# Decoder layer on eight cores: first loads on a second queue, x by column halves, value bias added to the cross columns, new orders

## The diff under test

- xT1, xT0 and ctx0 are issued by ScalarE's queue, as its first steps; the rest stays with SyncE, in another order (wq_s first, wk_s behind wv_c, mask and bv).
- x comes by halves of its 256 columns, each with the tokens of all four batches; a projection waits for both.
- The mask comes in one transfer that repeats it, not in two.
- VectorE sets the ones ahead of the query stack.
- `bias_out`, `bias_copy` and `bv_rep` are gone. The four `cross_oT` steps (copy of the turned attention output from PSUM) move from ScalarE to VectorE and add bv there; `x2_base` adds bo alone.
- All five lists, and the banks and buffers in them, are new.

```diff
 PE_TABLE = """
-k_self.0:2 q_self.0:3 q_self.1:5 k_self.1:4 v_self.0:3 v_ctx.0:01 self_max.0.1:45 self_max.1.1:23 self_max.0.0:01
-self_max.1.0:45 any_keys.0:7 k_ctx.0:23 self_max_row.0:0 k_ctx.1:45 self_max.2.1:01 self_max.3.0:23 self_scores.0.0:01
+q_self.0:0 k_self.0:4 q_self.1:3 k_self.1:5 v_ctx.0:23 self_max.1.0:45 self_max.0.1:01 v_self.0:2 self_max.1.1:01
+self_max.0.0:45 k_ctx.0:23 self_max_row.0:7 self_max.3.1:01 k_ctx.1:45 self_max.2.1:01 self_max.2.0:23 any_keys.0:7
...
 ACT_TABLE = """
-k_hi.0 q_hi.0 ctx_hi.0 q_hi.1 w_hi.wv_c w_hi.wk_c k_hi.1 v_copy.0 vc_copy.0 ctx_hi.1 kx_hi.0 kx_32.0 kx_hi.1 kx_32.1
+load.xT1 load.xT0 load.ctx0 w_hi.wv_c q_hi.0 ctx_hi.0 w_hi.wk_c k_hi.0 q_hi.1 k_hi.1 vc_copy.0 v_copy.0 ctx_hi.1
...
 DVE_TABLE = """
-qset_s.0 ones_set.0 k_lo.0 q_lo.0 w_lo.wv_c bv_rep.0 mask_prep.0 q_lo.1 k_lo.1 w_lo.wk_c smax_red.0.1 smax_red.1.1
+spare.0 ones_set.0 qset_s.0 qset.3 q_lo.0 w_lo.wv_c k_lo.0 q_lo.1 w_lo.wk_c k_lo.1 vs_ones.0 mask_prep.0 smax_red.1.0
...
 SP_TABLE = """
-load.wk_s load.xT0 load.mask load.wq_s load.ctx0 load.xT1 load.wv_c load.bv load.wv_s load.wk_c k_stack.0.1
-k_stack.0.2 k_stack.0.0 q_stack.0.2 q_stack.0.0 q_stack.0.1 load.ctx1 k_stack.1.1 q_stack.1.2 q_stack.1.1 load.bk
-load.wo_s k_stack.1.0 k_stack.1.2 q_stack.1.0 load.bq load.ctx2 srow_dma.0.0 srow_dma.0.1 load.x load.wq_c load.w_up
+load.wq_s load.wv_c load.mask load.bv load.wk_s load.bk load.wk_c load.ctx1 load.wv_s q_stack.0.0 q_stack.0.1
+q_stack.0.2 k_stack.0.0 k_stack.0.1 k_stack.0.2 load.ctx2 q_stack.1.1 q_stack.1.2 k_stack.1.0 q_stack.1.0 k_stack.1.2
+load.bq k_stack.1.1 load.w_up srow_dma.0.0 srow_dma.0.1 load.x load.wo_s srow_dma.1.1 srow_dma.1.0 k_cstack.0.2
...
         def load(q, name):
...
-                       "w_up": (w_raw[0][:], w_up), "w_down": (w_raw[1][:], w_down)}
-            for p in range(2):
-                cols = slice(p * JOINT * TOK, (p + 1) * JOINT * TOK)
-                sources[f"xT{p}"] = (xT_sb[:, :, cols], xT[:, :, cols])
+                       "w_up": (w_raw[0][:], w_up), "w_down": (w_raw[1][:], w_down),
+                       "mask": (mask_u8[:], mask[None].to_broadcast([SIDES, BATCH, CTX]))}
+            for k in range(HALVES):
+                sources[f"xT{k}"] = (xT_sb[:, k, :], xT[:, k, :])
...
             def x2_base(b, _):
-                pool.wait_ge(*dve_n("bias_copy"))
+                pool.wait_ge(loaded["bo_loaded"], 16)
...
-            def bv_rep(_, __):
+            def cross_oT(b, _):
+                if b >= 2:
+                    dve.wait_ge(*pe_n("cross_out", b - 2))
                 dve.wait_ge(loaded["bv_loaded"], 16)
-                dve.tensor_copy(bv_cols[:], bv_sb[:, :, None].to_broadcast([128, HALVES, TOK])).then_inc(dve_done["bv_rep"], 1)
-
-            def bias_copy(_, __):
-                dve.wait_ge(loaded["bo_loaded"], 16)
-                dve.wait_ge(*pe_n("bias_out"))
-                dve.tensor_tensor(bo_sb[0:TOK, :], bank("bias_out")[0:TOK, 0:DIM], bo_sb[0:TOK, :], ALU.add).then_inc(dve_done["bias_copy"], 1)
+                dve.wait_ge(*pe_n("cross_norm_turn", b))
+                dve.tensor_tensor(oT["cross"][b % 2][:], halves(bank("cross_norm_turn", b)),
+                                  bv_sb[:, :, None].to_broadcast([128, HALVES, TOK]), ALU.add).then_inc(dve_done["cross_oT"], 1)
...
             def self_project(p, name, step):
                 dst = start(step, p)
                 pe.wait_ge(loaded[f"{name}_loaded"], 16)
-                pe.wait_ge(loaded[f"xT{p}_loaded"], 16)
+                for k in range(HALVES):
+                    pe.wait_ge(loaded[f"xT{k}_loaded"], 16)
...
-            def bias_out(_, __):
-                pe.wait_ge(*dve_n("bv_rep"))
-                project_out(("bias_out",), "wo_c", bv_cols)
```

More of the change, by code:

```diff
@@ new lines @@
+self_max.0.0:45 k_ctx.0:23 self_max_row.0:7 self_max.3.1:01 k_ctx.1:45 self_max.2.1:01 self_max.2.0:23 any_keys.0:7
+self_scores.0.0:01 self_scores.0.1:45 self_max.3.0:23 self_scores.1.0:01 self_values.0.0 self_values.0.1
+self_max_row.1:1 self_scores.1.1:23 self_turn.0:5 v_self.1:0 self_norm_turn.0:4 self_values.1.0 self_values.1.1
+self_scores.2.0:45 self_scores.3.0:23 self_scores.2.1:01 self_out.0:7 self_values.2.0 self_values.2.1
+self_scores.3.1:01 self_turn.1:5 self_values.3.0 self_turn.2:2 self_norm_turn.1:4 x1_turn.0:7 self_values.3.1
@@ new lines @@
+q_cross.0:2 self_norm_turn.2:3 self_out.1:4 self_turn.3:2 k_ctx.2:01 self_out.2:5 x1_turn.1:3 self_norm_turn.3:2
+cross_max.0.1:45 q_cross.1:7 cross_max.0.7:01 cross_max.0.3:45 v_ctx.1:23 cross_max.0.0:45 cross_max.0.4:01
+self_out.3:7 x1_turn.2:3 cross_max.0.2:01 q_cross.2:7 cross_max.0.5:45 cross_max.0.6:23 v_ctx.2:01 cross_max_row.0:3
+cross_max.1.5:45 cross_max.1.3:23 k_ctx.3:01 cross_max.1.0:45 cross_max.1.6:23 w_sum.0:7 cross_scores.0.0:45 w_sum.1:7
+cross_max.1.4:01 cross_scores.0.1:23 cross_max.1.7:45 cross_values.0.0 cross_max.1.2:01 cross_scores.0.2:23
@@ new lines @@
+cross_max.1.1:45 cross_values.0.1 cross_scores.0.3:01 cross_max.2.5:23 cross_values.0.2 cross_scores.0.4:45
+cross_max_row.1:7 cross_max.2.2:01 x1_turn.3:2 cross_values.0.3 cross_max.2.6:45 cross_scores.0.5:23 cross_max.2.0:01
+q_cross.3:7 cross_max.2.7:45 cross_max.2.4:23 cross_values.0.4 cross_values.0.5 cross_scores.1.0:45 cross_max.2.1:01
+cross_turn.0:7 cross_max.2.3:23 cross_scores.1.1:45 cross_scores.1.2:01 cross_values.1.0 cross_max_row.2:2
+cross_scores.1.3:45 cross_values.1.1 cross_norm_turn.0:7 cross_scores.1.4:23 cross_scores.1.5:01 cross_max.3.0:45
@@ new lines @@
+cross_values.1.2 cross_values.1.3 cross_max.3.2:23 cross_values.1.4 cross_values.1.5 cross_max.3.4:01
+cross_scores.2.0:45 cross_max.3.6:23 cross_out.0:7 cross_max.3.7:45 cross_scores.2.1:01 cross_values.2.0
+cross_max.3.3:23 cross_scores.2.2:45 cross_max.3.1:01 cross_turn.1:7 cross_scores.2.3:23 cross_max.3.5:45
+cross_values.2.1 cross_values.2.2 cross_scores.2.4:01 cross_max_row.3:5 v_ctx.3:23 cross_scores.2.5:01
+cross_norm_turn.1:4 cross_values.2.3 cross_values.2.4 cross_values.2.5 cross_scores.3.0:01 cross_scores.3.1:45
@@ L79 @@
+cross_scores.3.2:23 cross_out.1:7 cross_turn.2:0 cross_scores.3.3:23 cross_values.3.0 cross_scores.3.4:45
+cross_scores.3.5:01 cross_norm_turn.2:7 cross_values.3.1 cross_values.3.2 cross_values.3.3 cross_values.3.4
+cross_values.3.5 ffn_in.0:4 cross_out.2:2 cross_turn.3:7 ffn_in.1:5 up.0.1:4 up.0.0:1 cross_norm_turn.3:0 up.1.0:5
+cross_out.3:7 up.1.1:2 ffn_in.2:4 gram.0:0 down.0:1 up.2.1:2 ffn_in.3:7 up.2.0:0 gram.1:5 up.3.0:2 up.3.1:0 down.1:5
+gram.2:1 gram.3:4 down.3:5 down.2:3
 """
 ACT_TABLE = """
-k_hi.0 q_hi.0 ctx_hi.0 q_hi.1 w_hi.wv_c w_hi.wk_c k_hi.1 v_copy.0 vc_copy.0 ctx_hi.1 kx_hi.0 kx_32.0 kx_hi.1 kx_32.1
@@ L92 @@
-xn_scale.3 gelu.2.0 gelu.2.1 xnT_hi.3 h_hi.2.1 h_hi.2.0 gelu.3.0 h_hi.3.0 gelu.3.1 h_hi.3.1
+load.xT1 load.xT0 load.ctx0 w_hi.wv_c q_hi.0 ctx_hi.0 w_hi.wk_c k_hi.0 q_hi.1 k_hi.1 vc_copy.0 v_copy.0 ctx_hi.1
+kx_hi.0 ctx_hi.2 kx_32.0 kx_hi.1 kx_32.1 self_exp.0.0:0 self_exp.0.1:3 self_exp.1.0:1 self_attn_copy.0 self_exp.1.1:2
+wsign.0 self_oT.0 v_copy.1 self_attn_copy.1 self_exp.2.0:2 self_exp.2.1:0 self_exp.3.0:3 self_attn_copy.2
+self_exp.3.1:1 self_norm.0 x1T_copy.0 self_oT.1 self_attn_copy.3 qx_32.0 qx_hi.0 self_oT.2 wabs.0 self_norm.1 kx_hi.2
@@ new lines @@
+x1T_copy.1 kx_32.2 self_oT.3 qx_32.1 qx_hi.1 self_norm.2 vc_copy.1 ctx_hi.3 x1T_copy.2 wsign.1 wabs.1 vc_copy.2
+qx_32.2 qx_hi.2 kx_hi.3 kx_32.3 cross_exp.0.0:0 cross_exp.0.1:4 self_norm.3 cross_exp.0.2:0 cross_exp.0.3:4
+cross_exp.0.4:2 x1T_copy.3 cross_exp.0.5:3 qx_32.3 qx_hi.3 cross_attn_copy.0 cross_exp.1.0:0 cross_exp.1.1:2
+cross_exp.1.2:3 cross_exp.1.3:0 cross_exp.1.4:1 cross_exp.1.5:3 cross_attn_copy.1 cross_exp.2.0:3 cross_exp.2.1:0
+cross_exp.2.2:3 cross_exp.2.3:1 cross_exp.2.4:0 cross_exp.2.5:3 vc_copy.3 cross_attn_copy.2 cross_exp.3.0:1
@@ L93 @@
+cross_exp.3.2:2 cross_exp.3.1:4 cross_exp.3.3:0 cross_exp.3.4:1 cross_exp.3.5:4 xn_scale.0 xn_scale.1
+cross_attn_copy.3 xnT_hi.0 gelu_table.0 xnT_hi.1 gelu.0.1 h_hi.0.1 gelu.0.0 h_hi.0.0 xn_scale.2 gelu.1.0 gelu.1.1
+h_hi.1.1 xnT_hi.2 h_hi.1.0 xn_scale.3 xnT_hi.3 gelu.2.1 gelu.2.0 h_hi.2.0 h_hi.2.1 gelu.3.0 gelu.3.1 h_hi.3.1 h_hi.3.0
 """
 DVE_TABLE = """
-qset_s.0 ones_set.0 k_lo.0 q_lo.0 w_lo.wv_c bv_rep.0 mask_prep.0 q_lo.1 k_lo.1 w_lo.wk_c smax_red.0.1 smax_red.1.1
-smax_red.1.0 smax_red.0.0 srow_hi.0 srow_lo.0 smax_red.2.1 smax_red.3.0 vs_ones.0 query_table.0 smax_red.3.1
@@ L112 @@
-ffn_stats.1 h_lo.3.1 ffn_aggr.1 hden.2 hr.2 ffn_veps.1 ffn_resid.2 gdiag.3 ffn_stats.2 ffn_norm.1 ffn_norm.0 hden.3
-ffn_aggr.2 hr.3 ffn_veps.2 ffn_resid.3 ffn_stats.3 ffn_aggr.3 ffn_veps.3 ffn_norm.2 ffn_norm.3
+spare.0 ones_set.0 qset_s.0 qset.3 q_lo.0 w_lo.wv_c k_lo.0 q_lo.1 w_lo.wk_c k_lo.1 vs_ones.0 mask_prep.0 smax_red.1.0
+smax_red.0.1 smax_red.0.0 smax_red.1.1 srow_hi.0 srow_lo.0 smax_red.3.1 smax_red.2.1 query_table.0 smax_red.2.0
+smax_red.3.0 srow_hi.1 srow_lo.1 self_recip.0 self_o_norm.0 self_resid.0 self_stats.0 self_aggr.0 self_veps.0
```

(53 more changed lines are left out.)

66 lines of the change are left out of this document (7 added, 59 removed).

## The program it belongs to

```python
def layer(x, ctx, mask):                       # x (32,100,256), ctx (32,361,256), mask (32,361)
    x = layernorm(x + self_attention(x))       # 16 heads of 16, no bias, full 100 x 100
    x = layernorm(x + cross_attention(x, ctx, mask))
    x = layernorm(x + ffn(x))
def cross_attention(q, kv, mask):
    qm, km, vm = heads(q @ Wq.T + bq), heads(kv @ Wk.T + bk), heads(kv @ Wv.T + bv)
    scores = where(mask, qm @ km.T / 4, -1e8)
    return merge(softmax(scores) @ vm) @ Wo.T + bo
def ternary_linear(x, w):                      # used twice in ffn, gelu (exact) between
    alpha = mean(abs(w))
    w_q = sign(w) * (abs(w) > 0.5 * alpha)
    return (x / (rms(x) + 1e-8)) @ w_q.T
```

## Baseline

| | us |
|---|---|
| median of 2 runs | 120.69 (120.32 to 121.07) |
| profiled execution | 121.57 |
| span of its slowest core | 119.7 |
| spans of the eight cores | 116.6 to 119.7 |
| busy: TensorE / VectorE / ScalarE / GpSimd | 105.1 / 81.6 / 76.5 / 36.0 |

### Profiler output for the unedited kernel

The page is one execution under the profiler, slowest core; times in us unless marked ns, Lnnn a source line. Parts: engine busy times, 40 slices in busy tenths (PEclk is TensorE's granted clock), DMA queues, the critical chain, the costliest instruction groups (busy, mean ns, idle before and its releaser), DMA issues.

```text
span 119.7 us, 3702 instructions; the slowest of 8 cores (116.6 to 119.7 us)
## 1 busy us (share of the span) xinstructions
PE 105.1 (88%) x1446; PEld 81.5 (68%) x1446; DVE 81.6 (68%) x205; ACT 76.5 (64%) x137; POOL 36.0 (30%) x45
## 2 busy tenths in 40 slices
PE   0997989759999989999989999999999999999920
PEld 0986876347776757767655666666876898999910
DVE  5012679175616961899869889799975885958971
ACT  4014651877356889988987677863799999385000
POOL 7944105000074356276038114000030302410640
PEclk9999999995589999999998699999999999999999
DMA  2899758959516702664041024000000000000022
GB/s 67 163 220 328 161 193 140 158 112 287 207 61 182 275 2 54 197 239 138 30 151 29 0 69 162 19 5 0 7 1 5 0 5 0 0 11 0 8 68 68
DMA packets 9556, 11.45 MB, mean 96 GB/s; under 512 B 3170, under 2 KB 7746, under 8 KB 9282
## 3 DMA queue, kind: packets, MB, share of 16 engines
q1 hardware_dynamic: 9538, 11.20, 34.1%
HBM read 6.63 MB, written 0.41 MB: 59 GB/s over the span
## 4 chain that ended last, share of the span: by engine, by line
PE 51%; DVE 14%; ACT 11%; DMA 9%; SPq 5%; issue 5%; POOL 1%; POOLq 1%; DVEq 0%; ACTq 0%
PE psum L902 26%; PE psum L1020 9%; DMA xT_sb<-in_xT 5%; DVE nmax_c L709 4%; PE psum L1004 4%; DMA arena<-q_parts 4%; PE psum L969 4%; PE psum L1049 3%; PE psum L1044 2%; SPq L345 2%; ACT qx L583 2%; SPq L349 2%; ACT w_raw L605 2%; ACT kx L504 2%; ACT kx_parts L504 1%
## 5 line engine op out<-in xcount | busy, mean ns | idle before, releaser
L709 DVE TENSOR_REDUCE nmax_c<-psum 100x2 f32<-100x722 f32 x32 | 27.6, 903 | 2.7 <-PE psum L969 2.6
L538 ACT ACTIVATE prob<-psum 128x800 f32<-128x800 f32 (+2 forms) x32 | 25.7, 838 | 4.6 <-PE psum L1004 3.6
L420 POOL TENSOR_TENSOR ctx_parts<-ctx_sb,ctx_parts 128x722 f16<-128x722 f32 x4 | 6.2, 1556 | 24.0 <-ACT ctx_parts L499 24.0
L1020 PE MATMUL psum<-prob,v_c 128*32 128x100 f32 (+1 forms) x384 | 12.5, 263 | 0.0
L441 POOL TENSOR_TENSOR power_cross<-mv_cross,exponents 100x2 f32<-100x2 f32 x4 | 3.5, 881 | 26.5 <-DVE mv_cross L786 26.5
L703 DVE TENSOR_REDUCE nmax_s<-psum 100x8 f32<-100x800 f32 x8 | 7.5, 984 | 4.8 <-PE psum L960 4.8
L969 PE MATMUL psum<-kst_c,qst_c 64*100 64x361 f16 x64 | 10.0, 351 | 0.8 <-DVE nmax_c L709 0.4
L1020 PEld LDWEIGHTS psum<-prob,v_c 128*32 128x32 f32 (+1 forms) x384 | 8.6, 113 | 2.2 <-issue 1.1
L902 PE MATMUL psum<-wv_c_parts,ctx_parts 128*128 128x256 f16 (+1 forms) x72 | 8.5, 273 | 0.0
L1004 PE MATMUL psum<-qst_c,kst_c 64*128 64x100 f16 (+1 forms) x192 | 8.4, 215 | 0.1
L902 PE MATMUL psum<-ctx_parts,wk_c_parts 128*128 128x361 f16 x48 | 8.0, 317 | 0.2 <-DVE nmax_s L703 0.2
(11 more groups left out here) (137 smaller groups left out, 220.5 us busy)
## 6 DMA issues: line engine op xcount, KB each, us to landing
kst_c<-kx_parts SPq DMA_DIRECT2D x12, 180.5 KB
ctx_sb<-in_ctxT SPq DMA_DIRECT2D x4, 361.0 KB, 4.8
w_raw<-in_w_up SPq DMA_DIRECT2D x1, 1024.0 KB, 9.0
w_raw<-in_w_down SPq DMA_DIRECT2D x1, 1024.0 KB, 7.8
arena<-k_parts SPq DMA_DIRECT2D x6, 100.0 KB, 3.3
arena<-q_parts SPq DMA_DIRECT2D x6, 100.0 KB, 2.3
qst_c<-qx_parts SPq DMA_DIRECT2D x12, 50.0 KB, 1.9
xT_sb<-in_xT SPq DMA_DIRECT2D x2, 200.0 KB, 5.7
```

What stands on the lines that cost most here:

```text
L420: pool.tensor_tensor(ctx_parts[b % 2][:, 1], ctx_sb[b % CBUFS][:], ctx_parts[b % 2][:, 0], ALU.subtract)\
L538: act.activation(prob[of_prob[0]][0:keys, :, :], pair(f"{step}_scores", b, u)[0:keys, :, 0:QUAD * TOK], ACT.Exp)\
L709: dve.tensor_reduce(nmax_c[b][:, :, j], pair("cross_max", b, j)[0:TOK, :, 0:CTX], AX.X, ALU.max, negate=True)\
L1020: last = pe.matmul(attn[rows, quad, 0:TOK], v_of(8 * half + 2 * quad + e), probs[0:keys, e, m * TOK:(m + 1) * TOK], start=first and m < HA ...
```

## On the chip

The edit cost 2.6% of the run time.

The changed kernel took 124.84 us (median of 11 executions, 123.54 to 133.99), the kernel before 121.13 us beside it (10 executions). The ratio is 1.026, 95% interval 1.022 to 1.031: slower by 2.6%, some 3.1 us.

The account below looks back on a forecast made before the run. The prediction took the kernel as bound by TensorE from about 40 to 110 us and by input ahead of that; 1.4 + 1.0 - 0.2 = 2.2 us gained, forecast 118.3 us, range 115.8 to 121.2 us.

Parts of the forecast that it names:

- The start and SyncE's shorter list: Ahead of the self stage: no 0.89 us wait for x's second half, three fewer SyncE transfers; together 1.4 us gained.
- the 1.7 us of saved issue work: On SyncE, ahead of the second pair's last stack part: three transfers fewer at 0.54 to 0.57 us each.
- The bias product: On TensorE, which has almost no gaps there: dropping this product of 1.03 us gains 1.0 us.
- Moving four column steps to VectorE: Cross column copies leave ScalarE; VectorE pays 1.7 us less 0.7 us dropped work; 0.2 us lost where TensorE limits.
- The warning case: At the start: shared DMA engines delay wk_s, second projection after 11 us, stacks slip; 122.5 us; slower by over 2%: 0.11.
- The delayed cross maxima from VectorE: In the cross stage: the slower case, 122.5 us in all, also had added VectorE work delay these maxima.
- The sum: Whole kernel: 1.4 + 1.0 - 0.2 = 2.2 us gained; the reordered lists may add or take a microsecond.

## Looking back

### Why the prediction was wrong

The prediction was 118.3 us, faster by 2%, in a range that ended at 121.2 us; the kernel took 124.84 us, slower by 2.6%.

**The main cause.** The data for the first products come late. The new start alone (x whole and from a second queue, the second projection weight fifth in SyncE's list), put into the old kernel, cost 1.9% (1.008 to 1.029) at the granted clock of the old kernel (0.977 against 0.978): that is the larger part of the 2.6%, shown. All of x had to land before the first projection, which started at 6.6 to 8.9 us over the eight cores in place of 5.9 to 6.4.

**The second cause** is half clock on TensorE. The mean granted clock fell from 0.978 to 0.970, and the slowest of eight cores sets the time. TensorE pauses for 0.4 to 1.2 us ahead of the first self scores (0.9 to 3.0 us before the change), and for 0.4 and 0.5 us at the start of the cross stage (0.4 us once before); behind these pauses some cores fell to half clock for 3.4 or 6.8 us. Filling them with products that nobody reads took the ratio from 1.026 to 1.010 (the cross stage's alone: 1.015) and the granted clock to 0.986. That shows that half clock costs the changed kernel some 1.6 points. It does not show that the change brought all of them, since 0.986 is more than the old kernel was granted, and the old kernel was not run with its pauses filled.

How the two share the loss is an estimate. The mean over the cores rose by 2.3 us (117.0 to 119.3). On cores granted 0.988 of the clock or more, which had no full stretch of 3.4 us at half clock, it rose by 1.1 us (115.7 to 116.8); with the new start alone these took 117.4 us. So about half of the loss stays without half clock, and even that is what the start costs less what the rest of the change gives back. Putting the old load order back into the changed kernel gave nothing (1.028), but that kernel doesn't settle it: ScalarE's new list begins with the split of wv_c, which now landed later, so ScalarE waited until 10.4 to 10.9 us and made the first self parts at 11.0 to 11.4 us, 7.8 to 9.2 us in the old kernel.

Point by point:

- *The start and SyncE's shorter list, counted as 1.4 us gained.* This step failed. The prediction put the first projection near 7 us, the second near 10, and the end of the four about as before, at 13 to 15 us. Before, the four ended at 12.8 to 13.3 us. Now they ended at 14.5 to 15.0 us on six cores, and at 15.9 and 17.1 us on the two that started at 8.60 and 8.85 us and ran the first two projections at up to 3.0 us in place of 1.5 (on core 3 the fourth starts at 15.62 and takes 1.52). x, wv_c and ctx0 were now in flight ahead of wk_s: the DMA engines were busy for 100% of 6 to 10 us on core 5 and moved 334 GB/s, and x, issued at 0.74 us, was awaited until 8.5 us. The Trainium skill says in "DMA: Bandwidth & Descriptors", section "Issuing engines are not separate DMA queues", that transfers of several engines run on the same 16 DMA engines, and that only the issuing time is saved. The trace agrees: a second queue did not bring x in sooner. Nor did the 1.7 us of saved issue work arrive: the last stack part of pair 1 was issued at 18.6 to 21.3 us over the eight cores (19.7 on average), at 18.6 to 20.5 before (19.4). The issue work was not what held the first stacks back: ahead of them SyncE already waited 1.7 to 3.0 us for the first projection's parts, and now waits 3.3 to 6.2 us; they are issued at 9.0 to 12.5 us in place of 8.4 to 9.8. SyncE of core 5, before and after (us in total, times, longest):

```profile
SPq L355 <- ACT k_parts L482: 3.0, 2, 2.2
```

```profile
SPq L352 <- ACT q_parts L474: 5.0, 1, 5.0
```

The first self score product starts at 25.9 to 28.6 us, 24.6 to 26.8 before (in the old lists with the bias change alone: 24.2 to 25.4).
- *The bias product, 1.0 us gained.* Right in kind, its size not settled. With the bias change alone the stretch from the first self score to the first cross maximum was 0.2 to 0.5 us shorter at like clock. In the new lists it took 18.6 to 19.1 us at full clock, against 20.4 to 21.3 us at full clock in the old lists with the new start; about 0.5 us of that is work that the new lists have elsewhere.
- *Moving four column steps to VectorE, 0.2 us lost.* Right for the new lists: from the first cross maximum to the end the cores took 70.8 to 70.9 us at full clock, as before (70.5 to 71.1). In the old lists the same move made it 74.2 to 75.2 us, since VectorE waited in order and TensorE fell to half clock behind it on every core.
- *What was left out.* The sum had no term for the granted clock, though the page before showed two 5s in it. In the profiled execution of before every core had half clock between 26 and 36 us, where TensorE also pauses for data: the old lists took 20.4 to 21.3 us over the self stage without it and 21.1 to 21.5 us with 3.4 us of it. In the changed kernel the same 3.4 us cost 1.6 us there (20.5 against 18.9 us, means over 3 and 4 cores), and 1.0 us more between 61 and 69 us, on 5 of 8 cores instead of 1.
- *The warning case* (wk_s as late as the second half of x, the second projection behind 11 us, 122.5 us) had the right place, not the right course. Five cores did wait 0.9 to 2.1 us for wk_s, but their second projection still started at 10.1 to 10.6 us. It started behind 11 us on core 3 alone (11.65), which did not wait for wk_s: its first projection had started at 8.85 us and run slowly. The delayed cross maxima from VectorE did not happen.
- *The sum.* 2.2 us taken from the 120.69 us of the old kernel give 118.5 us; the forecast of 118.3 has 0.2 us more that no term gives.

The Trainium skill describes the gate in "TensorE: Matmul & The Clock Gate", Part 1: its table has two states, 1.2 and 2.4 GHz, and "the default state is throttled, and activity releases the throttle." The traces agree: stretches of the changed kernel are granted 0.5 or 1.0, and with useless products in the pauses seven of eight cores stayed at 1.0 from 25 to 110 us.

### What to carry to other kernels

The best two cores of the changed kernel's profile ended at 115.8 and 115.9 us, ahead of every core of the old one's (116.6 us), and that misleads: over all executions that were compared, cores at 0.988 of the clock or more took 116.8 us now and 115.7 before. Compare cores of like clock over several executions before you say what a change won. The metric is the slowest core, so predict the start as a spread over cores, not as the profiled core's value, and give a first load that all work waits for the worst of that spread.

When steps are reordered, list the pauses of TensorE of 0.4 us and more before and after, and what stands behind each. A pause that costs 0.5 us can be followed by 3.4 us at half clock; where the work behind it keeps TensorE full, that took another 1.0 to 1.6 us here. Filling it with products into an unused PSUM bank is cheap to try.

A queue of its own for the first loads brought nothing here, where the DMA engines were full (334 GB/s, 100% busy) and everything loaded was needed. Ordering the loads by which product needs them first is what this suggests; no run tested it. The lists of the engines that work on the loads have to be moved with them: with the old load order and the new lists, ScalarE idled 8.4 to 8.8 us for a weight that its list takes first.

### What the runs showed of the hardware

Short pauses of TensorE were followed by half clock, though not always. Behind pauses of 0.4 and 0.5 us, five of eight cores of the changed kernel had 3.4 us at half clock between 61 and 69 us; three had the same pauses and stayed at 1.0. With the column steps moved in the old lists, all eight cores paused 1.3 us near 75 us, and all eight had 3.4 us at half clock within 4 us of the start of that pause. With products of 64 and 128 columns in the first two pauses no core fell between 60 and 70 us, and with two more of 128 columns ahead of the self scores none fell between 25 and 40 us, where four had; two cores still paused there, for up to 1.3 us. Each of the two filled kernels still had one core that fell near 50 us, both behind a longer wait for the cross q parts, 2.3 us in the first and 3.4 us in the second; two other cores of the second waited 2.1 and 2.2 us there and did not fall. These counts are from one profiled execution of each kernel.

The first projections took 3.0 us in stretches where the granted clock of the profile reads 1.00, as on core 3 between 8 and 12 us. It was twice the 1.52 us of the third one. The first clock record of that core is at 14.2 us, and the column reads 1.00 ahead of it, so near the start durations have to be read beside that column:

```profile
8.00:10.00 2.00, 1.15 (x4) 1.18 (x5) 0.00 (x0) 0.63 (x1) 0.00 (x0) 1.00 1.01 324
```
